# Cross-attention scores from three bf16 parts, and TensorE work of the loop in 128x32 column tiles

**Profile.** How to read it: one execution, slowest core, us unless ns; L and a number is a source line. 1 busy time by engine, 2 the same in 40 slices (tenths; PEclk the granted TensorE clock), 3 DMA queues, 4 the chain that set the end, 5 groups by cost and what they waited for, 6 DMA issues and landing times. The chain is left out here.

```text
span 351.2 us, 6751 instructions
## 1 busy us (share of the span) xinstructions
PE 292.6 (83%) x2077; PEld 171.5 (49%) x2077; DVE 178.0 (51%) x533; ACT 174.4 (50%) x250; POOL 130.1 (37%) x161
## 2 busy tenths in 40 slices
PE   2745699999998999999999999999931079999980
PEld 1614454455545555545546545444421047877760
DVE  1244523447637656656764772533266005667761
ACT  1202266765765666666667665775700114454440
POOL 4024407216315524623723631520032002667674
PEclk9999899999999999999999999999985558999997
DMA  6108998187079059139229308100070022300000
GB/s 177 30 26 214 397 278 193 39 231 160 2 204 203 1 142 236 31 108 245 51 45 266 77 30 233 26 15 2 0 200 17 7 62 63 79 22 30 21 25 6
DMA packets 32383, 36.82 MB, mean 105 GB/s; under 512 B 3409, under 2 KB 24404, under 8 KB 32224
## 3 DMA queue, kind: packets, MB, share of 16 engines
q1 hardware_dynamic: 29216, 32.66, 36.4%
q0 software_dynamic: 1248, 2.14, 1.9%
q10 hardware_dynamic: 1888, 1.64, 1.7%
HBM read 25.00 MB, written 11.88 MB: 105 GB/s over the span
## 5 line engine op out<-in xcount | busy, mean ns | idle before, releaser
L505 ACT ACTIVATE p<-psS 128x1024 f32<-128x1024 f32 x128 | 131.0, 1024 | 67.3 <-PE psS L369 66.8
L369 PE MATMUL psS<-qst,kst 128*128 128x512 f32 x256 | 94.4, 451 | 0.0
L369 PE MATMUL psO<-p,vaug 128*32 128x256 f32 x1024 | 81.8, 391 | 0.4 <-ACT p L505 0.4
L369 PEld LDWEIGHTS psS<-qst,kst 128*128 128x128 f32 x256 | 38.7, 190 | 52.1 <-issue 49.0
L753 POOL TENSOR_SCALAR qst<-qrep,weights_sb 128x1024 fp32r<-128x1024 f32 x32 | 35.4, 1120 | 5.4 <-DMA qrep<-q_parts 5.4
L369 PEld LDWEIGHTS psO<-p,vaug 128*32 128x32 f32 x1024 | 20.2, 108 | 35.0 <-issue 19.3
L768 POOL DMA_INDIRECT slots<-x2s,slot x16 | 16.5, 1029 | 43.1 <-DVE slot L112 40.7
L732 POOL TENSOR_TENSOR xb<-xrow,bias_rows_sb 128x256 f32<-128x256 f32 x8 | 5.9, 736 | 61.0 <-DMA xrow<-x 61.0
L1269 POOL DMA_INDIRECT out<-y,xs x23 | 23.8, 1037 | 5.2 <-issue 5.2
L1141 DVE TENSOR_TENSOR hid<-silu,psU 128x352 f32<-128x352 f32 x23 | 12.0, 522 | 23.6 <-ACT silu L1240 23.6
L1265 POOL TENSOR_TENSOR rstd<-ve,half 128x1 f32<-128x1 f32 x23 | 13.0, 567 | 26.2 <-DVE ve L1158 26.0
(11 more groups left out here) (140 smaller groups left out, 418.9 us busy)
## 6 DMA issues: line engine op xcount, KB each, us to landing
kst<-k_parts SPq DMA_DIRECT2D x32, 256.0 KB, 5.5
k_parts<-ksplit SPq DMA_DIRECT2D x8, 512.0 KB, 3.7
qrep<-q_parts SPq DMA_DIRECT2D x32, 128.0 KB, 3.5
gu<-gate_up SPq DMA_DIRECT2D x1, 2816.0 KB, 12.5
ctxb<-ctxT SPq DMA_DIRECT2D x8, 256.0 KB, 6.6
q_parts<-qsplit SPq DMA_DIRECT2D x8, 256.0 KB, 2.6
xs<-slots SPq DMA_DIRECT2D x23, 66.0 KB, 1.8
outputs_and_sums<-oS SPq DMA_DIRECT2D x20, 64.0 KB, 2.5
```

The source lines that it names most:

```text
L369: return nc.tensor.matmul(out_, l, r, start=start, stop=stop, **k)
L505: nc.scalar.activation(p2[:, c % NP2, :], psS[:, c % 2, :], ACT.Exp, scale=SCALE, bias=-CEILING).then_inc(probs_ready, 1)
```

**Timings so far.**

| what | value |
|---|---|
| time, median of 3 runs | 351.63 us (349.76 to 352.74) |
| profiled execution, its own time | 352.99 us |
| its span in the trace | 351.2 us |
| TensorE (PE) busy | 292.6 us, 83% |
| TensorE weight loads (PEld) busy | 171.5 us, 49% |
| VectorE (DVE) busy | 178.0 us, 51% |
| ScalarE (ACT) busy | 174.4 us, 50% |
| GpSimd (POOL) busy | 130.1 us, 37% |

**Reference program.**

```python
def attn(x):                 # one head of 128, scale 1/sqrt(8)
    q, k, v = x @ Wq + bq, x @ Wk + bk, x @ Wv + bv
    return softmax(q @ k.T * scale) @ v @ Wo + bo

def cross(x, ctx):           # 16 heads of 8
    q, k, v = x @ Wq + bq, ctx @ Wk + bk, ctx @ Wv + bv      # split into heads
    A = softmax(einsum('blhe,bshe->bhls', q, k) * scale)
    return einsum('bhls,bshd->blhd', A, v).reshape(B, L, 128) @ Wo + bo

x = layernorm(x + attn(x))
x = layernorm(x + cross(x, ctx))
x = layernorm(x + experts(x))   # 8 experts, width 352, the one with the largest router logit
```

**Patch.** Scores: q and k are each split into three bf16 parts (the high one on VectorE, the two others by a copy and a subtraction each on GpSimd). A score product now contracts 128 rows as two heads of 64 rows, each of eight pairs of parts times eight elements; q's rows of the other head are zeros that are set once. q is laid out by DMA alone, and the weights' columns are put in another order for this. Every product beside the scores (batches 0 to 7) is issued as four products on 128x32 column tiles, the scores too; transposes there become ordinary products with the identity. The squares for the bound and their product are bf16. The loop over batches 2 to 5 becomes straight code for all. The order of the DMA queue's issues in a batch changes. The version that runs only if the bound fails is adapted to the new order of columns (not shown).

```diff
--- before.py
+++ after.py
@@ -216,13 +219,14 @@
     rstd1 = sb("rstd1", [P, QT])
     x1 = sb("x1", [P, QT, D])
     ctxb = sb("ctxb", [P, SC])
-    qsplit = sb("qsplit", [P, 2, S], F32R)
-    ksplit = sb("ksplit", [P, 2, SC], F32R)
-    sq = sb("sq", [P, S], F32R)
-    sk = sb("sk", [P, SC], F32R)
-    kst = sb("kst", [P, 2, G, SC], F32R)
-    qrep = sb("qrep", [P, G, S])
-    qst = sb("qst", [P, 2, G, J, S], F32R)
+    qsplit = sb("qsplit", [P, NP, S], BF16)
+    ksplit = sb("ksplit", [P, NP, SC], BF16)
+    qrest = sb("qrest", [P, S])
+    krest = sb("krest", [P, SC])
+    sq = sb("sq", [P, S], BF16)
+    sk = sb("sk", [P, SC], BF16)
+    kst = sb("kst", [P, 2, U, SC], BF16)
+    qst = sb("qst", [P, 2, U, 2, S], BF16)
...
@@ -243,8 +247,8 @@
     warm = sb("warm_exp", [P, 1])
     NE = w["next_slot"].shape[1]
     r = routing_buffers(sb, QT, NE)
-    qd = nc.dram_tensor("q_parts", [2, P, S], F32).ap()
-    kd = nc.dram_tensor("k_parts", [2, P, SC], F32).ap()
+    qd = nc.dram_tensor("q_parts", [2, NP, P // 2, S], BF16).ap()
+    kd = nc.dram_tensor("k_parts", [NP, P, SC], BF16).ap()
...
 
     block = ctx.enter_context(nc.Block())
 
     def rounds(eng, one):
 
-        for i in range(-2, lo):
-            one(i, i % 2, parts(i, B))
-        with eng.Fori(0, (hi - lo) // 2) as r:
-            for p in range(2):
-                one(lo + p + 2 * r, p, parts(lo, B))
-        for i in range(hi, B + 1):
+        for i in range(-2, B + 1):
             one(i, i % 2, parts(i, B))
 
     @block.sync
@@ -307,9 +308,8 @@
             if "qk1" in steps and (not isinstance(i, int) or i > -2):
                 sp.wait_ge(filled[BANK["v1"]], number("v1", i, 1))
                 load_x(i + 2)
-                if isinstance(i, int) and i < 0:
-                    sp.wait_ge(xb_ready, i + 2)
-                    load_rows(i + 2)
+                sp.wait_ge(xb_ready, i + 2)
+                load_rows(i + 2)
...
+                for n in (i + 2, QD_IN * (i + 2), KD_IN * (i + 2), QST_IN * (i + 1), KST_IN * (i + 1), CH * i, 64 * i, i - 1, number("v2", i)):
                     sp.compute_val(n)
-
-                if not isinstance(i, int) or i >= 0:
-                    sp.wait_ge(kst_in, 64 * (i + 1))
-                    sp.wait_ge(qrep_in, 64 * (i + 1))
-                sp.wait_ge(taken[BANK["q2"]], number("q2", i))
-                sp.dma_start(qd.rearrange("c p s -> p c s"), qsplit[:].bitcast(F32)).then_inc(qd_in, 16)
-                sp.wait_ge(taken[BANK["k2"]], number("k2", i))
-                sp.dma_start(kd.rearrange("c p s -> p c s"), ksplit[:].bitcast(F32)).then_inc(kd_in, 16)
             if "y2" in steps and "T0" not in steps:
                 sp.wait_ge(o_out, 64 * i)
                 if not isinstance(i, int) or i > 1:
                     sp.wait_ge(aT_ready, i - 1)
                 sp.dma_start(oT[:], od.rearrange("(n e) g j s -> (e g j) n s", n=2)).then_inc(att_in, 16)
-            if "qk1" in steps and (not isinstance(i, int) or i >= 0):
-                sp.wait_ge(xb_ready, i + 2)
-                load_rows(i + 2)
             if "k2" in steps:
-                sp.wait_ge(qd_in, 16 * (i + 2))
+                q = 1 - p
                 if not isinstance(i, int) or i >= 0:
-                    sp.wait_ge(qst_ready, i + 1)
-                for c in range(4):
-                    sp.dma_start(qrep[32 * c:32 * c + 32],
-                                 qd[c // 2].rearrange("(g r) s -> r g s", g=G)).then_inc(qrep_in, 16)
-                sp.wait_ge(kd_in, 16 * (i + 2))
+                    sp.wait_ge(qst_in, QST_IN * (i + 1))
+                sp.wait_ge(qlow_ready, i + 2)
+                for half in range(2):
+                    sp.dma_start(qd[half].rearrange("n p s -> p n s"), qsplit[64 * half:64 * half + 64]).then_inc(qd_in, 16)
+                if not isinstance(i, int) or i >= 0:
+                    sp.wait_ge(kst_in, KST_IN * (i + 1))
+                sp.wait_ge(klow_ready, i + 2)
+                sp.dma_start(kd.rearrange("n p s -> p n s"), ksplit[:]).then_inc(kd_in, 16)
+                sp.wait_ge(qd_in, QD_IN * (i + 2))
+                if isinstance(i, int) and i == -1:
+                    sp.wait_ge(qst_cleared, 1)
                 if not isinstance(i, int) or i >= 1:
                     sp.wait_ge(scores_done, CH * i)
-                for c in range(4):
-                    sp.dma_start(kst[32 * c:32 * c + 32, q].bitcast(F32),
-                                 kd[c % 2].rearrange("(g r) s -> r g s", g=G)).then_inc(kst_in, 16)
+                for half in range(2):
+                    rows = qd[half].rearrange("n (e u) s -> (n e) (u s)", u=U)
+                    at = 64 * half
+                    sp.dma_start(qst[at:at + 2 * NP * E, q, :, half, :],
+                                 rows.unsqueeze(0).broadcast_to([2, NP * E, U * S])).then_inc(qst_in, 16)
+                    at += 2 * NP * E
+                    sp.dma_start(qst[at:at + 2 * E, q, :, half, :], rows[0:2 * E]).then_inc(qst_in, 16)
+                sp.wait_ge(kd_in, KD_IN * (i + 2))
+                for half in range(2):
+                    at = 64 * half
+                    for part in range(NP):
+                        n = K_PARTS.count(part)
+                        rows = kd[part:part + 1, 64 * half:64 * half + 64].rearrange("o (e u) s -> o e (u s)", u=U)
+                        sp.dma_start(kst[at:at + n * E, q].rearrange("p u s -> p (u s)"),
+                                     rows.broadcast_to([n, E, U * SC])).then_inc(kst_in, 16)
+                        at += n * E
                 if not isinstance(i, int) or i + 2 < B:
                     sp.wait_ge(filled[BANK["v2"]], number("v2", i))
                     load_ctx(i + 2)
@@ -365,10 +371,22 @@
 
     @block.tensor
     def _(pe):
-        def mm(out_, l, r, start=True, stop=True, **k):
+        def mm_whole(out_, l, r, start=True, stop=True, **k):
             return nc.tensor.matmul(out_, l, r, start=start, stop=stop, **k)
 
+        def mm_columns(out_, l, r, start=True, stop=True):
+            for n in range(P // 32):
+                last = mm_whole(out_[32 * n:32 * n + 32], l[:, 32 * n:32 * n + 32], r, start, stop,
+                          tile_position=(0, 32 * n), skip_group_check=True)
+            return last
+
+        def turn_columns(out_, l, ident):
+            return mm_columns(out_, l, ident)
+
         def step(name, i, p):
+            beside_scores = 0 <= i < B
+            mm = mm_columns if beside_scores else mm_whole
+            turn = turn_columns if beside_scores else nc.tensor.transpose
             bank = ps[BANK[name]]
             fill = number(name, i)
             if not isinstance(fill, int) or fill > 1:
@@ -393,7 +411,7 @@
             elif name == "p1T":
                 for kt in range(QT):
                     for n in range(QT):
-                        last = nc.tensor.transpose(bank[:, kt * S + n * P:kt * S + (n + 1) * P],
+                        last = turn(bank[:, kt * S + n * P:kt * S + (n + 1) * P],
                                                    p1[:, n, kt * P:(kt + 1) * P], w["ident"])
             elif name == "y1":
                 pe.wait_ge(taken[BANK["v1"]], number("v1", i))
@@ -403,7 +421,7 @@
             elif name == "x1T":
                 pe.wait_ge(x1_ready, i + 3)
                 for n in range(QT):
-                    last = nc.tensor.transpose(bank[:, n * P:(n + 1) * P], x1[:, n, :], w["ident"])
+                    last = turn(bank[:, n * P:(n + 1) * P], x1[:, n, :], w["ident"])
             elif name == "q2":
                 pe.wait_ge(taken[BANK["x1T"]], number("x1T", i, 1))
                 last = mm(bank[:, 0:S], w["wq2"][:], x1T_of(i + 1))
@@ -428,7 +446,7 @@
             elif name == "x2T":
                 pe.wait_ge(x2_ready, i)
                 for n in range(QT):
-                    last = nc.tensor.transpose(bank[:, n * P:(n + 1) * P], x2s[:, n, 0:D], w["ident"])
+                    last = turn(bank[:, n * P:(n + 1) * P], x2s[:, n, 0:D], w["ident"])
             elif name == "ct":
                 pe.wait_ge(chosen_ready, i)
                 last = count_chosen(mm, bank, r, w)
@@ -454,13 +472,15 @@
 
             g, kt = c // KT, c % KT
             if c == 0:
-                pe.wait_ge(kst_in, 64 * (i + 1))
-                pe.wait_ge(qst_ready, i + 1)
+                pe.wait_ge(kst_in, KST_IN * (i + 1))
+                pe.wait_ge(qst_in, QST_IN * (i + 1))
             if c >= 2 or not isinstance(i, int) or i > 0:
                 pe.wait_ge(probs_ready, CH * i + c - 1)
             for jj in range(J // 2):
-                last = mm(psS[:, c % 2, jj * 2 * S:(jj + 1) * 2 * S], kst[:, p, g, kt * P:(kt + 1) * P],
-                          qst[:, p, g, 2 * jj:2 * jj + 2, :])
+                u = J // 2 * g + jj
+                for n in range(P // 32):
+                    last = mm_whole(psS[32 * n:32 * n + 32, c % 2, jj * 2 * S:(jj + 1) * 2 * S],
```

(81 more changed lines are left out.)

**Estimate beforehand.** TensorE was taken to set the pace: 16 x 0.85 + 7 = 21 us per batch, 21.5 to 22 with waits. About 7.5 batches x 5.5 us = 41 us off 351.6 gave 310 us, range 292 to 332.

**Effect.** The edit cost 34.2% of the run time.

The changed kernel takes 471.94 us (median of 4 runs, 470.06 to 473.18) against 351.93 us before: a ratio of 1.342, 95% interval 1.334 to 1.350. It is slower by 120 us, on the other side of the forecast and far outside its range.

What follows compares the result with a forecast made beforehand.

Steps and rivals of the forecast that it cites:

- the other side of the forecast: Whole kernel: forecast faster, 310 us from 351.6; chances faster 0.88, same 0.05, slower 0.07.
- the landing time of k: DMA of k's copies in the kernel before: 5.5 us to land, at a DMA share of 0.53.
- the new chain: Operands of q and k, split on GpSimd, write, copy: claimed to end inside 21 us, barely.
- no more turns on TensorE: Steady stage, TensorE: one tiling beside the scores removes the array running empty between 128x128 products and 128x32 tiles.
- a chunk falls from 1.26 to 0.85 us: TensorE, a chunk of scores with values, without small products: 0.85 us, below the exponential's 1.024.
- scores were put at 0.55 and values at 0.30 us: TensorE, per chunk: eight score passes of 512 columns 0.55 us; values stream for roughly 0.29, with scores 0.85.
- Small products were put at 7 us a batch: TensorE: streaming kept though issued in four to eight times as many pieces; 7 us remain of 27 after 16 x 1.26.
- 21 was forecast: TensorE's need per batch: about 16 x 0.85 + 7 = 21 us, against ScalarE's 17.6.
- The forecast batch of 21.5 to 22 us: Steady stage: TensorE's 21 us plus in-order waits, above all for attention outputs returning by DMA before y2.
- the 41 forecast for the whole change: Whole kernel's gain: about 7.5 batches x 5.5 us = 41 us, from 351.6 to 310 us.
- The rival that was named: TensorE: tiles don't stream at once or pieces cost issue; chunk 1.4, small products 9 us, 383 us; slower 0.07.

**Why the prediction was wrong.**

**The main cause.** The change loads q and k from DRAM by DMAs whose source repeats rows, with the repeat as the first dimension, of size 2 or 3. Such a DMA is carried by about that many of the 16 DMA engines, as far as their mean busy share tells: while TensorE waited for k, the share was 0.17 and then 0.12, at 71 and 51 GB/s. The loads of a batch were issued by 214 us of the trace and usable at 230; TensorE stood still for some 16 us a batch, and a batch grew from 28.0 to 40.5 us. In two runs this was shown by itself. The kernel before, with the same bytes of k but each row repeated twice by the first dimension, took 434.26 us instead of about 354. And the repaired kernel, the change with q and k laid out so that each load reads 16 rows as its first dimension and writes every eighth partition (2 MB a batch instead of 1.5), took 336.6 us; with the same rows named in another order, first dimension 2 instead of 16 and no row repeated, it took 576.19 us. So it is the size of the first dimension that counts, not the repeat. The Trainium skill says this in DMA: Bandwidth & Descriptors, section Rules for kernel authors: a small outermost dimension, such as a leading broadcast of c copies, keeps the whole DMA on at most c engines. By that rule, these loads use two or three; the shares here agree.

**The step that failed.** The prediction took the landing time of k from the old loads, 5.5 us for copies of 256 KB with 32 rows as first dimension, and concluded that the new chain "should still end inside 21 us, barely". The form of the new loads was not read. In the changed kernel the chain takes 40.5 us from a batch's first scores to the next batch's operands (189.74 to 230.20 us of the trace), twice the 21 allowed. In the repaired kernel it nearly always ends in time: between 90 and 245 us TensorE waits for k for 3.1 us in all. Of the 120 us lost, the start explains 27 (the first scores come at 66.54 us instead of 39.54, since the first batch's operands come by such loads too) and the seven steps between batches some 7 x 12.5 = 88.

**What held: no more turns on TensorE.** The forecast was that a chunk falls from 1.26 to 0.85 us on TensorE; it is 0.86. That the sum fits so well is luck: scores were put at 0.55 and values at 0.30 us, and both are 0.43 from start to start. Small products were put at 7 us a batch, the rest of a stretch of 27 us; outputs left 28.0 us apart, which would have left 7.8. With tiles they add up, from start to start, to about 8.1 (six steps of 0.87 us, the others 0.1 to 0.47), so TensorE needs 16 x 0.86 + 8.1 = 21.9 us where 21 was forecast.

**What was too large: the gain from that.** The forecast batch of 21.5 to 22 us was out of reach even without operand bytes: with the loads of 16 rows cut to 64 bytes a row (batches 2 to 7 then compute with the q and k of batches 0 and 1) the kernel took 335.78 us, 24.0 us a batch. TensorE works its queue in order and loses about 2 us a batch waiting: on the timeline of one batch about 1 us ahead of values, where the profile names the exponential if it names anything, and 1.1 us at the output product y2, released by VectorE, whose work just before it waited for the attention outputs from DRAM. With whole 128x128 products in that run instead of tiles it took 345.78 us. So the tiles give 10 us, not the 41 forecast for the whole change. The repaired kernel beats the one before by 16 us; what gives the rest, the bf16 scores or the q layout without GpSimd, no run separates.

**The rival that was named.** The way to a slower kernel was seen in tiles that do not stream at once, at 383 us. They do stream at once: eight score products of 512 columns, 0.41 us each, pass in 0.43 us from start to start. The loss came from another stage.

**Straight code** was not priced. Alone in the kernel before it measured 1.0075 of its time (1.0029 to 1.0121), so it is not the cause.

**What to carry to other kernels.**

Before counting the bytes of a DMA, read its access pattern as written: loads with a first dimension of 2 or 3 kept the DMA share at 0.12 to 0.17 here and those with 16 at 0.56 to 0.99, so repeats belong into separate loads or into the layout in DRAM. A DMA share that sits at 0.12 or 0.17 in a wait fits two or three engines of sixteen at work, not a busy chip. When a change speeds up one engine, cost the new form of every transfer that feeds it, not only its size, before summing the gain.

**What was not expected of the hardware.**

Which partitions a load writes matters too. Eight loads of k into 16 neighbouring partitions each moved 132 to 139 GB/s at a share of 0.97 to 0.99; with the same rows at a step of 8 partitions it was 169 to 199 GB/s at a share of 0.56 to 0.75, a load of k landed 3.0 us after its issue instead of 7.8, and the kernel went from 361.54 to 336.58 us. (q's loads were cut from three into eight in the same edit.) The Trainium skill, SBUF — State Buffer, section Door 1: The DMA port swizzle, says that the rate depends on how many ports the partitions reach, four neighbouring partitions sharing one; these two runs agree, and no run here shows the ports themselves.

Loads also held up TensorE's own instructions. In tiles it runs 4,122 products instead of 2,077, and the profile counts 36 instruction transfers of 16 KB instead of 16. Beside the 2 MB of operands a batch that went to neighbouring partitions TensorE paused eight times, up to 3.82 us and 19.1 us in all, between 60 and 250 us; with loads of 64 bytes a row, or with the same 2 MB spread over partitions, there was no such pause in the loop. In the records of that trace each of the eight pauses ends 1.2 to 1.8 us after one of the instruction transfers ended (the longest ends at 132.11 us, the transfer ran from 129.58 to 130.76). So it paused for instructions; that the operand bytes made them late is inferred from the runs without such bytes or with them spread.

A wait for operands is paid a second time through the clock. In the idle stretch of the changed kernel the granted clock is 0.50 (1.2 of 2.4 GHz), and the first products after it start at that level: groups of scores, values and projections that start 0.43 us apart at full clock were 0.82 to 0.86 us apart until about 193 us, which is some 2 us a batch. Two stretches behind the wait (us, busy time of the five engines, clock, DMA share, GB/s):

```profile
189.00:192.00 3.00, 2.27 (x24) 1.00 (x28) 0.29 (x1) 1.02 (x1) 0.72 (x1) 0.50 0.06 22
194.00:197.00 3.00, 2.73 (x48) 1.15 (x44) 1.99 (x4) 1.67 (x2) 1.80 (x4) 1.00 0.46 77
```
